# Transposed one-hots by a compare on VectorE, and edge stages with loops over eight PSUM banks

**Profile.** The page is one execution under the profiler, slowest core; times in us unless marked ns, Lnnn a source line. Parts: engine busy times, 40 slices in busy tenths (PEclk is TensorE's granted clock), DMA queues, the critical chain, the costliest instruction groups (busy, mean ns, idle before and its releaser), DMA issues. The chain is left out here.

```text
span 11947.2 us, 145647 instructions
## 1 busy us (share of the span) xinstructions
PE 5556.7 (47%) x28523; PEld 4608.2 (39%) x28524; DVE 4117.8 (34%) x12227; ACT 3660.0 (31%) x9441; POOL 6476.5 (54%) x6800
## 2 busy tenths in 40 slices
PE   2666566656656666666513333333342333333332
PEld 1444444544444545455413233333331333333332
DVE  6333333333334444444412222222251222322226
ACT  1444444444444444444302111121120111111112
POOL 0555555555466666666356555565516556556561
PEclk6788778887877777777655555555555555555555
DMA  4212112212222222222222222222212222222221
GB/s 115 59 56 57 53 54 57 59 53 56 57 72 65 65 64 64 65 64 65 64 65 61 56 61 59 58 62 56 61 29 62 60 57 60 57 59 61 56 61 34
DMA packets 565320, 716.87 MB, mean 60 GB/s; under 512 B 203990, under 2 KB 454602, under 8 KB 563595
## 3 DMA queue, kind: packets, MB, share of 16 engines
q0 software_dynamic: 214032, 440.06, 14.4%
q1 hardware_dynamic: 345932, 261.83, 7.5%
q10 hardware_dynamic: 5193, 13.44, 0.3%
HBM read 627.86 MB, written 86.89 MB: 60 GB/s over the span
## 5 line engine op out<-in xcount | busy, mean ns | idle before, releaser
L641 POOL DMA_INDIRECT big<-q_table,idx_stage x3328 | 3215.7, 966 | 2213.9 <-PE bank L759 959.5
L1032 POOL DMA_INDIRECT big<-xl_table,idx_stage x3328 | 3209.9, 965 | 2218.3 <-ACT msg L1174 1242.7
L1228 PE MATMUL bank<-msg,onehot 128*128 128x66 f32 x6656 | 1661.6, 412 | 2010.1 <-issue 1667.2
L1228 PEld LDWEIGHTS bank<-msg,onehot 128*128 128x128 f32 x6656 | 1528.2, 323 | 2043.5 <-issue 1786.7
L527 DVE TENSOR_TENSOR onehot<-iota,dst_rel 128x512 f32<-128x512 f32 x1664 | 1148.7, 694 | 2850.6 <-remote 1745.0
L1138 DVE TENSOR_TENSOR wide<-wide,bank 128x66 f32 x3328 | 742.3, 223 | 3432.1 <-issue 1670.8
L767 PE MATMUL bank<-msg,onehot 128*128 128x67 f32 (+1 forms) x6656 | 1075.5, 317 | 915.3 <-issue 776.6
L759 PEld LDWEIGHTS bank<-big,onehot_t 128*128 128x128 f32 x6656 | 1177.0, 249 | 612.2 <-issue 612.2
L767 PEld LDWEIGHTS bank<-msg,onehot 128*128 128x128 f32 x6656 | 1038.4, 238 | 963.1 <-issue 874.2
L756 PE MATMUL bank<-big,ident 128*128 128x512 f32 x1664 | 1245.2, 840 | 38.1 <-DMA big<-q_table,idx_stage 30.4
L1172 ACT ACTIVATE msg<-work 128x8 f32 (+1 forms) x832 | 172.7, 208 | 3217.1 <-remote 2897.3
(11 more groups left out here) (212 smaller groups left out, 3800.2 us busy)
## 6 DMA issues: line engine op xcount, KB each, us to landing
big<-turned SPq DMA_DIRECT2D x832, 128.0 KB
big<-q_table,idx_stage POOLq DMA_INDIRECT x3328
turned<-wide SPq DMA_DIRECT2D x416, 128.0 KB
wide<-turned SPq DMA_DIRECT2D x416, 128.0 KB
big<-xl_table,idx_stage POOLq DMA_INDIRECT x3328
big<-in_edge_attr ACTq DMA_DIRECT2D x12, 1024.0 KB, 4.8
q_table<-wide SPq DMA_DIRECT2D x12, 1024.0 KB, 5.1
xl_table<-big SPq DMA_DIRECT2D x12, 520.0 KB, 4.5
```

Of the source, the lines that this page charges most:

```text
L641: pool.indirect_dma_start(out=ring[:, u, s % GROUP, :], out_offset=None, in_=k.q_table, in_offset=bass.IndirectOffsetOnAxis(ap=k.idx_stage ...
L1032: pool.indirect_dma_start(out=buf[:, s, :], out_offset=None, in_=k.xl_table, in_offset=bass.IndirectOffsetOnAxis(ap=k.idx_stage[:, s:s + 1 ...
L1228: last_one = nc.tensor.matmul(sum_bank[c % UNROLL][:, i * P:i * P + C + 2], k.onehot[:, c % UNROLL, i, :], k.msg[:, c % UNROLL, i, 0:C + 2 ...
```

**Timings so far.**

| what | value |
|---|---|
| time, median of 3 runs | 11949.66 us (11938.69 to 12019.32) |
| profiled execution | 11948.91 us, its span 11947.2 us |
| busy share PE, PEld, DVE, ACT, POOL | 47%, 39%, 34%, 31%, 54% |
| DVE one-hot (L527), x1664 | 1148.7 us, 694 ns each |
| ACT copy to `onehot_t` (L705), first stage, x416 | 247.9 us, 596 ns each |
| PE transposes (L747), x1664 | 350.1 us, 346 ns each |

**Computes.**

```python
def _cgconv(x, edge_index, Wf, bf, Ws, bs):
    j, i = (edge_index[0], edge_index[1])
    z = jnp.concatenate([x[i], x[j]], axis=-1)
    m = jax.nn.sigmoid(z @ Wf + bf) * jax.nn.softplus(z @ Ws + bs)
    return x + jax.ops.segment_sum(m, i, num_segments=x.shape[0])

def gat_conv(x, src, dst, edge_attr, W, We, att_s, att_d, att_e, bias):
    ...
    alpha = jax.nn.leaky_relu(a_src[src2] + a_dst[dst2] + a_edge, 0.2)
    amax = jax.ops.segment_max(alpha, dst2, num_segments=n)
    ex = jnp.exp(alpha - amax[dst2])
    den = jax.ops.segment_sum(ex, dst2, num_segments=n)
    p = ex / den[dst2]
    return jax.ops.segment_sum(xl[src2] * p[..., None], dst2, num_segments=n) + bias

def reference(...):
    h = relu(_cgconv(x, edge_index, Wf1, bf1, Ws1, bs1))
    x = _layernorm(x + relu(_cgconv(h, edge_index, Wf2, bf2, Ws2, bs2)))
    h = relu(batch_norm(gat_conv(x, ..., W0, ...)))
    return _layernorm(x + batch_norm(gat_conv(h, ..., W1, ...)))
```

**Modification.** The setup stage now also writes, for each edge, its destination's row within the block in bf16 to `rel_rows`. All four edge stages fetch these numbers, two groups at a time, broadcast to the 128 partitions, and VectorE compares them with the partition's own number: the result is the transposed one-hot (`turned`), in float32 for `cg_edges` and bf16 for `gat_edges`. The transposes, both copies by ScalarE and the bf16 tensor `turned` in DRAM are gone. In `cg_edges` the pre-activations and the sums have four PSUM banks each and `soft` four slots; the loop body holds eight groups; the lags between the steps are longer, and the message one-hot is built right after the message.

```diff
+CG_UNROLL = 8
+CG_ITERS = GROUPS // CG_UNROLL
+CG_PAIRS = CG_UNROLL // 2
+PAIRS = UNROLL // 2
 ...
-        self.turned = nc.dram_tensor("turned", (GROUPS, P, GROUP * P), BF16, kind="Internal").ap()
+        self.rel_rows = nc.dram_tensor("rel_rows", (STEPS, P), BF16, kind="Internal").ap()
 ...
+            for b in range(NBATCH):
+                sp.wait_ge(s_rb, b + 1)
+                sp.dma_start(k.rel_rows[b * P:(b + 1) * P, :], rel_bf[b % 2]).then_inc(s_kept[b % 2], 16)
             sp.wait_ge(s_x, 32)
             sp.wait_ge(s_gw, 16)
+            for i in range(2):
+                sp.wait_ge(s_kept[i], 16 * ((NBATCH + 1 - i) // 2))
 ...
+                wait(v, s_kept[b % 2], 16 * (b // 2))
+                nc.vector.tensor_scalar(rel_bf[b % 2], gath[b % 2][:, KEY:KEY + P], off[:, b:b + 1], None, ALU.subtract).then_inc(s_rb, 1)
 ...
+def rel_slots(words, count):
+
+    return [words[:, q * GROUP * P:(q + 1) * GROUP * P].bitcast(BF16) for q in range(count)]
+
+
+def rel_row(k, pair):
+
+    return k.rel_rows.rearrange("(q s) e -> q (s e)", s=2 * GROUP)[ds(pair, 1), :].broadcast_to([P, 2 * GROUP * P])
 ...
+    rel = rel_slots(k.wide[:, 0:CG_PAIRS * GROUP * P], CG_PAIRS)
+    at = CG_PAIRS * GROUP * P
+    turned = k.wide[:, at:at + UNROLL * GROUP * P].rearrange("p (u i c) -> p u i c", u=UNROLL, c=P)
+
+    soft = k.work[:, 0:UNROLL * GROUP * P].rearrange("p (u i c) -> p u i c", u=UNROLL, c=2 * C)
+    pre = [k.psum[j][:, :].rearrange("p (i c) -> p i c", c=2 * C) for j in range(4)]
+    agg = k.psum[4:8]
 ...
-            def keep(it):
-                for u in range(UNROLL):
-                    sp.wait_ge(s_Tb, it * UNROLL + u + 1)
+            def fetch(it):
+                for q in range(CG_PAIRS):
+                    wait(sp, s_T, (it - 1) * CG_UNROLL + 2 * q + 2 if not isinstance(it, int) or it else 0)
                     sp.sem_inc(s_turn, 1)
-                    sp.dma_start(turned_rows(k, it, u), flat(slots[u])).then_inc(s_hold[u], 16)
-
-            def fetch(it):
-                for u in range(UNROLL):
-                    wait(sp, s_Tc, (it - 1) * UNROLL + u + 1 if not isinstance(it, int) or it else 0)
-                    sp.sem_inc(s_turn, 1)
-                    sp.dma_start(flat(slots[u]), turned_rows(k, it, u)).then_inc(s_hold[u], 16)
-
-            move = keep if layer == 0 else fetch
-            move(0)
-            with sp.Fori(1, ITERS) as it:
-                move(it)
+                    sp.dma_start(rel[q], rel_row(k, it * CG_PAIRS + q)).then_inc(s_rel[q], 16)
+            fetch(0)
+            with sp.Fori(1, CG_ITERS) as it:
+                fetch(it)
 ...
-                n = counts(v, it * UNROLL, -4, 3)
-
-                def onehot(c):
-                    wait(v, s_agg, n[c - 3])
-                    build_onehot(nc, k, k.onehot[:, c % UNROLL], it * ITER + c * GROUP).then_inc(s_S, 1)
+                n = counts(v, it * CG_UNROLL, -10, 5)
+
+                def onehot_t(c):
+                    if c % 2 == 0:
+                        v.wait_ge(s_rel[c // 2], it * 16 + 16)
+                    wait(v, s_X, n[c - 3])
+                    nc.vector.tensor_scalar(turned[:, c % UNROLL, :, :].rearrange("p i c -> p (i c)"),
+                                            rel[c // 2][:, c % 2 * GROUP * P:(c % 2 + 1) * GROUP * P],
+                                            k.iota_col[:, :], None, ALU.is_equal).then_inc(s_T, 1)
 
                 def softs(c):
-                    j = c % 2
+                    j = c % UNROLL
                     wait(v, s_ln, n[c + 1])
                     nc.vector.scalar_tensor_tensor(soft[:, j, :, f_half], pre[j][:, :, f_half], 0.0, soft[:, j, :, f_half], ALU.min, ALU.subtract).then_inc(s_softf, 1)
                     nc.vector.scalar_tensor_tensor(soft[:, j, :, s_half], pre[j][:, :, s_half], 0.0, soft[:, j, :, s_half], ALU.max, ALU.add).then_inc(s_softs, 1)
 
                 def message(c):
-                    j = c % 2
+                    j = c % UNROLL
                     wait(v, s_sig, n[c + 1])
                     wait(v, s_softs, n[c + 1])
-
-                    nc.vector.tensor_tensor(k.msg[:, c % UNROLL, :, 0:C], soft[:, j, :, f_half], soft[:, j, :, s_half], ALU.mult).then_inc(s_msg, 1)
+                    wait(v, s_agg, n[c - 3])
+                    nc.vector.tensor_tensor(k.msg[:, j, :, 0:C], soft[:, j, :, f_half], soft[:, j, :, s_half], ALU.mult).then_inc(s_msg, 1)
+                    build_onehot(nc, k, k.onehot[:, j], it * (CG_UNROLL * GROUP) + c * GROUP).then_inc(s_S, 1)
 
                 def accumulate(c):
-                    at = load_offsets(k, v, ACC_ROW, it * ITER + c * GROUP, GROUP, AW)
+                    at = load_offsets(k, v, ACC_ROW, it * (CG_UNROLL * GROUP) + c * GROUP, GROUP, AW)
                     wait(v, s_agg, n[c + 1])
                     wait(v, s_acc, n[c + 1])
                     for i in range(GROUP):
                         if i:
                             v.wait_ge(s_add, i)
                         to = acc[:, ds(at[i], width)]
-                        nc.vector.tensor_tensor(to, to, k.psum[4 + c % 2][:, i * P:i * P + width], ALU.add).then_inc(s_add if i < GROUP - 1 else s_acc, 1)
+                        nc.vector.tensor_tensor(to, to, agg[c % UNROLL][:, i * P:i * P + width], ALU.add).then_inc(s_add if i < GROUP - 1 else s_acc, 1)
                     v.sem_clear(s_add)
 
-                for u in range(UNROLL):
-                    stages(u, first, last, (0, onehot), (2, softs), (3, message), (4, accumulate))
-            pipelined(v, ITERS, iteration)
+                for u in range(CG_UNROLL):
+                    stages(u, first, last, (0, onehot_t), (3, softs), (4, message), (7, accumulate))
+            pipelined(v, CG_ITERS, iteration)
 
         @block.scalar
         def _(act):
             act.preload_act_table_set("natural_log_exp_and_others")
 
             def iteration(it, first, last):
-                n = counts(act, it * UNROLL, -4, 4)
-
-                def copy_t(c):
-                    if layer == 0:
-                        wait(act, s_T, n[c + 1])
-                        from_ = k.psum[c % 2][:, :].rearrange("p (i c) -> p i c", c=P)
-                    else:
-                        act.wait_ge(s_hold[c], it * 16 + 16)
-                        from_ = slots[c]
-                    wait(act, s_X, n[c - 1])
-                    nc.scalar.activation(k.onehot_t[:, c % 2, :, :], from_, ACT.Copy).then_inc(s_Tc, 1)
-
-                def copy_bf(c):
-                    if layer == 0:
-                        wait(act, s_hold[c], it * 16)
-                        nc.scalar.activation(slots[c], k.psum[c % 2][:, :].rearrange("p (i c) -> p i c", c=P),
-                                             ACT.Copy).then_inc(s_Tb, 1)
+                n = counts(act, it * CG_UNROLL, -6, 6)
 
                 def logs(c):
-                    j = c % 2
+                    j = c % UNROLL
                     wait(act, s_X, n[c + 1])
-                    wait(act, s_msg, n[c - 1])
+                    wait(act, s_msg, n[c - 3])
                     nc.scalar.activation(soft[:, j], pre[j], ACT.Abs).then_inc(s_act, 1)
                     act.wait_ge(s_act, 1)
                     nc.scalar.activation(soft[:, j], soft[:, j], ACT.Exp, scale=-1.0).then_inc(s_act, 1)
                     nc.scalar.activation(soft[:, j], soft[:, j], ACT.Ln, bias=1.0).then_inc(s_ln, 1)
 
                 def sigmoids(c):
+                    j = c % UNROLL
                     wait(act, s_softf, n[c + 1])
                     if layer == 0:
-
-                        nc.scalar.activation(k.msg[:, c % UNROLL, :, C:C + 2], k.ae[:, ds(it * ITER + c * GROUP, GROUP), :], ACT.Copy)
-                    nc.scalar.activation(soft[:, c % 2, :, f_half], soft[:, c % 2, :, f_half], ACT.Exp).then_inc(s_sig, 1)
-
-                for u in range(UNROLL):
-                    stages(u, first, last, (0, copy_t), (2, sigmoids), (1, logs), (0, copy_bf))
-            pipelined(act, ITERS, iteration)
+                        wait(act, s_agg, n[c - 3])
+                        nc.scalar.activation(k.msg[:, j, :, C:C + 2], k.ae[:, ds(it * (CG_UNROLL * GROUP) + c * GROUP, GROUP), :], ACT.Copy)
+                    nc.scalar.activation(soft[:, j, :, f_half], soft[:, j, :, f_half], ACT.Exp).then_inc(s_sig, 1)
+
+                for u in range(CG_UNROLL):
+                    stages(u, first, last, (3, sigmoids), (2, logs))
+            pipelined(act, CG_ITERS, iteration)
 
         @block.tensor
         def _(pe):
             def iteration(it, first, last):
-                n = counts(pe, it * UNROLL, -4, 4)
-                gathered = it * (16 * GROUP)
-
-                def transposes(c):
-                    if layer == 1:
-                        return
-                    wait(pe, s_S, n[c + 1])
-                    wait(pe, s_Tb, n[c - 1])
+                n = counts(pe, it * CG_UNROLL, -8, 7)
```

(113 more changed lines are left out.)

**Estimate beforehand.** GpSimd's gathers were taken as the floor, 5.0 us a group, 5.25 with low-clock spells: a gain of 1402 us over 416 groups in two stages, less 60, 30 and 60 us given back, so 10,700 us, range 10,400 to 11,080.

**Effect.** Faster: a run takes 4.1% less time than it did.

The changed kernel takes 11480.68 us (median of 4 runs, 11477.46 to 11490.66) against 11978.51 us for the kernel before on the same chip (4 runs, 11938.69 to 12019.32): ratio 0.9586, 95% interval 0.9545 to 0.9626. It is faster, but by 498 us and not by the 1,250 us forecast, and its time lies above the range. The profiled run took 11490.66 us, its span 11488.9 us, 458 us under the span before.

The account below looks back on a forecast made before the run.

Parts of the forecast that it names:

- a gather is issued every 1.25 us, so four need 5.0 us: First two edge stages: GpSimd's gathers, 0.95 + 0.30 us each, set a floor of 5.0 us a group, taken as 5.25.
- TensorE's low clock: First two edge stages: 5.70 us a group at the low clock; held throughout, the kernel would take near 11,070 us.
- the starting point: First two edge stages before the change: 7.34 and 6.53 us a group, from 130 GpSimd instructions to 32 groups.
- The rest is waiting in loops two groups deep: First two edge stages before: time beyond the engines' own is engines waiting for each other; the change makes loops four deep.
- VectorE's compare was priced at 0.69 us: First two edge stages: the added compare over 128x512 costs as much as the message one-hot, 0.69 us a group.
- VectorE would not be the limit: First two edge stages: Vector rises from 2.75 to 3.4 us a group, under GpSimd's 5.0 us.
- The strongest slower way: Compare holds GpSimd off its memory: issue 1.9 + 0.3 us, 8.8 us a group, about 13,500 us; slower given 0.03.
- Given back: Losses set against the gain: 60 us serial waits in the last two stages, 30 us setup, 60 us filling and draining.

**Why the prediction came out too far down.**

The forecast was 10,700 us, in a range of 10,400 to 11,080, because the two CGConv stages were to fall from 7.34 and 6.53 us a group of four tiles to 5.25 us, a gain of 1402 us over 416 groups each. The kernel took 11,481 us. **The main cause of the measured outcome is GpSimd's gathers: alone, with all other work of the stage left out, they took 2323 us of the second stage's 2471 us, 5.58 us a group and so already more than the 5.25 us forecast, and the second stage before, at 2538 us (6.10), had little left to give.** With everything at work the two stages now take 5.97 and 5.94 us a group. Without gathers they took 1382 and 1377 us.

- **The step that failed first: "a gather is issued every 1.25 us, so four need 5.0 us", taken as 5.25 us with something added for TensorE's low clock.** 1.25 us was read off two neighbouring gathers. It holds in a burst; alone, 128 gathers take 160 us at the start and 182 us once some 190 have gone out. The real stages run at 5.97 and 5.94 us. The 0.7 us that this term lacks are 416 x 2 x 0.7 = 580 us of gain that did not come. The lone gathers account for 0.33 us of it a group (5.58 against 5.25). The other 0.4 us come only with the other engines at work: in the changed kernel GpSimd hardly ever shows the slower issue, it goes on with gaps of 0.30 us, but its instructions are longer (178 us over both stages against the 946 ns of a lone one) and it pauses for TensorE (647 us). Counting over the whole second stage before would have warned: each of its batches of 128 gathers took 195 to 198 us, 1.52 us a gather, against 182 us for lone gathers.
- **The second step that failed: the starting point.** The prediction divided a stretch of the trace by the groups that GpSimd's instructions in it amount to. The stretch taken for the first stage ran 76 us past its last gather, the other 161 us, and so it got 7.34 and 6.53 us; from first to last gather it is 2941/416 = 7.07 and 2538/416 = 6.10. So 416 x (0.27 + 0.43) = 290 us of the gain were never there. 1402 - 580 - 290 is about the 526 us that came.
- **"The rest is waiting in loops two groups deep" was right for the first stage only.** GpSimd's pauses for TensorE were 832 us there and 442 us in the second; after, 647 us in both. The first stage had the transposes, ScalarE's two copies and the store; without them, and with the deeper loops, it became as fast as the second. The second stage had only ScalarE's copy of a fetched tile and got the same deeper loops, banks and compare; it gained 67 us. That splits the gain: about 403 us, the former lead of the second stage over the first, go with the work taken away, and some 60 us a stage with the rest. This split is a comparison of stages, no run took the parts one by one.
- **VectorE's compare was priced at 0.69 us.** It takes 0.51 us in the mean (median 0.49) from bf16 to float32 over 128x512, and 0.39 us from bf16 to bf16. The claim that VectorE would not be the limit held: with the gathers left out the stages ran at 3.32 us a group, VectorE busy 85% of the time.
- **The strongest slower way, the compare holding GpSimd off until an issue takes 1.9 us, did not come about.** A gather's mean length rose from 966 to 999 ns, and single ones from 0.94 to 1.30 us; this is 110 us over 3328 gathers. The trace puts it beside another instruction: of the gathers of both stages, the 1058 that overlap VectorE's message one-hot (a compare of two float32 operands, there before as well) last 1107 ns in the mean, the 807 that overlap the new compare 962 ns, and those that overlap neither 944 ns. In the kernel before, 925 overlap the one-hot, and they last 1016 ns; it now comes right behind the message. The Trainium skill ("SBUF — State Buffer", SBUF: two separate sides) says that GpSimd cannot write its descriptors while VectorE holds the port pair that they share, in VectorE's two-port modes. For the new compare the trace leaves room for some 13 us of such an effect over both stages; which mode it ran in no trace shows. An overlap is no proof of a cause, and no run here took the compare or the one-hot away alone.
- **TensorE's low clock did not set the time by itself.** The prediction put a group at 5.70 us of TensorE's time at the low level, the sum of the products' lengths. In the timeline of the changed kernel a group's products begin there 5.1 us after those of the group before (at 2202.54 and 2207.62 us), as they overlap, and 5.1 us is under the measured 5.94. At the high level it is 2.65 us (2207.62 and 2210.27). The mean granted clock was 0.74 and 0.75 after, 0.80 and 0.78 before, so it fell while the stages became faster. But GpSimd's pauses of over 1 us lie at the low level for 98% and 94% of their time, where it holds for about half of the stages, and with the gathers left out the clock was 1.00 throughout. What the clock adds to the pauses is open.
- **Given back:** 60 us were forecast for the last two stages' serial waits, 64 us came. Setup was to cost 30 us and cost 1 us. Filling and draining the deeper loops was to cost 60 us; from the last gather of a stage to the first of the next, and to the end of the kernel, the trace shows 2 us more than before.

The length of the loop bodies did not hold the new stages back: bodies of four groups in place of eight, on all engines or on some, took 11,486 to 11,491 us against 11,481, and the old kernel with bodies of eight took 11,890 us, no slower than its 11,985.

Open is how the late spells come about, the stretches in which TensorE starts late: products for which the program has no wait start 0.5 to 3.2 us late, and ScalarE once started 10 us after the products that it waited for. In most cycles the first such product comes 9 to 18 us after GpSimd resumed. They amount to 424 and 374 us in the two stages and vanish with the gathers. Fetches of instructions are not what they wait for: well inside the two stages the trace has three packets of these, beside some 600 late products. Open too is what they cost: GpSimd's total idle time a gather is 0.45 us without them and 0.48 us with them, but no run had the gathers at their pace and the spells gone.

**What to carry to other kernels.**

Before a gain is priced by an engine's issue rate, count that instruction over a whole stage and not over two neighbours, and cut the windows at the stage's first and last instruction; a run with that stream alone settles its floor (here 1.40 us a gather, where the timeline showed 1.25). The pauses of the engine that issues such a stream are no gain that can be booked in full, as without them the stream may run into its floor: here 5.58 us a group in place of 5.0. Two stages that differ mainly by the work to be removed give an estimate of its worth before anything is built: here the second stage's lead of 403 us was most of the gain.

**What the runs showed of the hardware.**

- Indirect gathers of 128 rows from GpSimd go out every 1.25 us for the first 187, then every 1.40 us for the most part (128 in 179 to 182 us), with nothing else running; the instruction stays at 0.95 us and the gap before it grows from 0.30 to 0.45 us. The Trainium skill ("DMA: Bandwidth & Descriptors", Anatomy of one DMA — SWDGE (gpsimd) path) says of the generation of descriptors: "You can emit a lot of descriptors before the incremental cost shows up". Whether this is that cost no run here tells.
- While gathers are issued in a row, products of TensorE for which the program has no wait start up to 3.2 us late: 424 and 374 us of such gaps of over 0.5 us in the two stages, none once the gathers are gone, and none in the kernel before, whose gathers pause more often (after 8 in most cases, here after 12 or 16).
- Twice as long loop bodies (TensorE's turn some 223 recorded instructions in place of 114) cost nothing that could be measured, and doubled bodies made the old kernel 0.75% faster.
- A compare of one 128x512 tile with a partition's number takes VectorE 0.51 us to float32 and 0.39 us to bf16 in the mean, both below the 0.69 us of the one-hot with two float32 operands.
- A gather that overlaps this one-hot on VectorE lasts 1107 ns in the mean, one that overlaps the new compare 962 ns, and one that overlaps neither 944 ns.
